# Softmax weights on one engine, a shorter cross attention pipeline, and an expert scatter that adds in memory

## The chip, the core and the metric

The kernel runs on one core of a Trainium2 chip. The metric is the device time of one execution in microseconds (us). TensorE does the matmuls, VectorE (DVE), ScalarE (ACT) and GpSimd (POOL) the elementwise work, SyncE (SP) issues most of the transfers, POOL the indirect ones.

## The reference

`x` and `ctx` have 16 sequences of 64 tokens with 256 features. Two layers follow each other, each an attention and a feed-forward part, both with a residual:

```
x = x + sigmoid_attention(layernorm(x), ctx)
x = x + moe0(layernorm(x))             # top 2 of 8 experts, hidden 176
x = x + cross_attention(layernorm(x), ctx)
x = x + block(layernorm(x))            # causal attention, then the top 2 of 8 experts, hidden 896
```

The change touches the third line and the end of the fourth. Cross attention:

```
Q = query @ Wq.T + bq;  K = key_value @ Wk.T + bk;  V = key_value @ Wv.T + bv   # 16 heads of 16
attn = softmax(einsum('bhsd,bhtd->bhst', Q, K) * scale)
ctx = einsum('bhst,bhtd->bhsd', attn, V);  return ctx @ Wo.T + bo
```

End of the block: each token has two experts with the gates softmax(top two logits):

```
for e in range(E):
    ye = silu(ht @ w1[e]) * (ht @ w3[e]) @ w2[e]
    out = out + we[:, None] * ye
return out.reshape(Bx, Sx, Dx) + residual
```

## The kernel before

The 1024 tokens are 8 tiles of 128 (two sequences each), X in SBUF the whole time. Each engine has its own instruction list, written out by hand, and semaphores between them; an engine works strictly in its list's order. There are five stages: sigmoid attention, dense mixture (`b_`), cross attention (`c_`), causal attention with routing (`d_`, `e_`), experts (`f_`).

**Cross attention.** Queries and keys are projected for pairs of tiles (L466 on TensorE, bias by ScalarE, L896), x is turned for a pair (L460, copied L902), values for a pair (L490, L911). POOL makes the keys block-diagonal with a mask (`c_kbds`, L1585). Then, per tile t: scores (L544) into the two banks `psc`; VectorE's `c_shift`: maximum (L1301) and subtraction into a buffer `e_c` (L1303); ScalarE's exp in place (`c_exps`, L922); VectorE's `c_sums`: sums (L1307), reciprocal (L1309), and heads 0 to 7 times the reciprocal (L1311), while POOL's `c_weights` does heads 8 to 15 (L1591). TensorE turns the weights (`c_turn_attn`, L555), ScalarE copies them (L918), TensorE multiplies with the values (L567), ScalarE adds a bias (L928), TensorE projects (`c_outs`, L575), VectorE adds to X (L1331). POOL adds the output bias to X (`c_bases`, L1595) and computes the normalisation of x for later tiles (L1542, L1544), whose statistics and application are VectorE's (L1096, L1105).

The loop runs over s = 0 to 10. In iteration s TensorE does the scores of s and turns the weights of s - 2; the outs are those of s - 3. So three `e_c` buffers are in use. In the same stage the weights of the next one are split into a high half (ScalarE, L935) and the rest (VectorE, L1281): pieces of 512 columns in s = 1, 2, of 1024 in s = 3 to 6, the others at the end.

**Experts.** Every token is written twice, in sorted order, into `slots` in memory: an expert's rows are contiguous, a row is 256 features and one word, 2 * token + k. An expert tile is 128 such rows: SP loads it (L342), and, if it is the last of its kind to be wanted, the next expert's weights of 2.7 MB into one of three slots (L345). TensorE turns it and does the products (L744, L758, L767, L774). VectorE copies the result (`f_copy_y`, L1500), POOL scatters it by the word into `expert_out`, which has two rows per token (`send`, L1672), and waits until it has landed before it takes the next tile's words (L1667).

At the end SP loads `expert_out` (2 MB, L357), VectorE adds the two rows of each token, times its gates, to X (L1527, 16 instructions), and SP stores (L361):

```
for t in range(NT + 1):
    for k, i, done in ((0, t, g_first), (1, t - 1, g_sum)):
        ...
        nc.vector.scalar_tensor_tensor(out=tile(X, i), in0=yk[:, i, k, :], ...
```

## Time and profile before

| | |
|---|---|
| median of 3 runs | 723.66 us (723.08 to 725.19) |
| the profiled execution | 723.27 us, its span 721.5 us |
| mean granted TensorE clock | 0.95 of full speed |
| TensorE busy | 626.5 us |
| VectorE, ScalarE, POOL busy | 365.8, 235.2, 191.9 us |
| cross attention, first shift to the next stage's first product | about 170 to 245 us |
| experts, first product to last | about 502 to 705 us |

A busy share is an average over stages with different limits; what counts for a change is which wait ends last in the stage that it touches.

### The profile page before, as it was taken

Reading aid. Unit: us, or ns where it says so; the run is one execution under the profiler, and the core shown is the slowest. Engines: PE = TensorE matmul, PEld = TensorE weight load, DVE = VectorE, ACT = ScalarE, POOL = GpSimd, SP = SyncE. Lnnn points to the kernel's source line nnn. Section 1 sums busy time; section 2 is a strip of 40 time slices with the busy share of each in tenths; the row PEclk is TensorE's granted clock in tenths of the full one; section 3 lists DMA queues with packets and bytes.
Section 4 is the critical chain, followed back from the end, with each engine's and each line's share of the span. In section 5 each row is a group of like instructions: output and inputs, shape, how many; then the busy total and the mean of one; then the engine's idle time right before and its main releaser. Section 6 shows DMA issues by size and latency. Waiting matters only on the chain.

```text
span 721.5 us, 12471 instructions
## 1 busy us (share of the span) xinstructions
PE 626.5 (87%) x4046; PEld 484.8 (67%) x4047; DVE 365.8 (51%) x822; ACT 235.2 (33%) x468; POOL 191.9 (27%) x257
## 2 busy tenths in 40 slices
PE   6798999977887679898998988883999999999990
PEld 4598999975665567786777767662566666666660
DVE  5665645535888665775966958535111111111113
ACT  3732322322565424334153242431222222222220
POOL 2200100034563244516435354323011110111010
PEclk9979999997899999999999999985999999999996
DMA  9499300007000000000000001304004444414005
GB/s 350 169 210 200 69 1 1 1 1 291 2 1 1 1 1 2 1 2 15 1 17 1 16 16 45 125 26 179 22 30 182 174 174 182 152 52 176 28 22 184
DMA packets 21168, 56.29 MB, mean 78 GB/s; under 512 B 3104, under 2 KB 16032, under 8 KB 19456
## 3 DMA queue, kind: packets, MB, share of 16 engines
q1 hardware_dynamic: 18288, 48.96, 21.4%
q0 software_dynamic: 1680, 4.60, 1.7%
q10 hardware_dynamic: 1152, 2.10, 0.8%
q8 instruction: 29, 0.48, 0.3%
q14 instruction: 19, 0.16, 0.1%
HBM read 77.36 MB, written 14.07 MB: 127 GB/s over the span
## 4 chain that ended last, share of the span: by engine, by line
PE 57%; DVE 17%; issue 10%; POOL 7%; DMA 5%; ACT 3%; SPq 1%; DVEq 0%; POOLq 0%; ACTq 0%
PE p L371 10%; PE p L758 7%; PE psc L758 7%; PE p L774 7%; POOL R L1647 6%; PE psc L371 4%; DMA WM<-in_w_f_dram 3%; PE psc L651 2%; PE p L662 2%; PE p L767 2%; DVE R_halves L1431 1%; DVE e_sb L1254 1%; DVE sums L1258 1%; PE p L385 1%; DVE mx L1251 1%
## 5 line engine op out<-in xcount | busy, mean ns | idle before, releaser
L1494 DVE TENSOR_TENSOR R<-R,psc 128x448 f32<-128x448 f32 x40 | 24.9, 621 | 123.9 <-PE psc L758 123.9
L371 PE MATMUL p<-WM_halves,xT_halves 128*128 128x352 f32 (+1 forms) x224 | 73.3, 375 | 0.0
L758 PE MATMUL p<-WM,R 128*128 (+1 forms) x160 | 68.6, 552 | 1.7 <-DMA WM<-in_w_f_dram 1.2
L758 PE MATMUL psc<-WM,R 128*128 (+1 forms) x160 | 66.7, 539 | 0.0
L774 PE MATMUL p<-WM,R 128*128 x266 | 60.5, 379 | 0.0
L774 PEld LDWEIGHTS p<-WM,R 128*128 128x128 f32 x266 | 50.5, 190 | 13.0 <-issue 7.1
L1647 POOL TENSOR_TENSOR R<-R 128x512 f32<-128x512 f32 x40 | 50.9, 1287 | 27.8 <-issue 14.8
L1050 ACT COPY R<-p 128x384 f32<-128x384 f32 (+1 forms) x39 | 20.7, 531 | 108.4 <-PE p L767 108.4
L673 PE MATMUL p<-WM_halves,R_halves 128*128 128x256 f32 x384 | 50.7, 288 | 3.1 <-DVE R_halves L1431 3.1
L673 PEld LDWEIGHTS p<-WM_halves,R_halves 128*128 128x128 f32 x384 | 47.2, 191 | 8.4 <-issue 8.4
L758 PEld LDWEIGHTS psc<-WM,R 128*128 128x128 f32 x160 | 30.5, 191 | 30.0 <-issue 30.0
L1672 POOL DMA_INDIRECT expert_out<-R,ids x19 | 18.7, 985 | 115.2 <-DVE R L1500 115.2
L1542 POOL TENSOR_SCALAR ve<-mv 128x1 f32<-128x1 f32 x32 | 6.2, 192 | 151.0 <-DVE mv L1097 150.2
L371 PE MATMUL p<-WQ_halves,xT_halves 128*128 128x512 f32 x96 | 39.8, 414 | 5.3 <-issue 2.8
L997 ACT COPY R<-p 128x512 f32<-128x512 f32 x32 | 18.7, 587 | 75.1 <-PE p L635 75.1
L371 PEld LDWEIGHTS p<-WM_halves,xT_halves 128*128 128x128 f32 x224 | 41.0, 199 | 3.1
L758 PEld LDWEIGHTS p<-WM,R 128*128 128x128 f32 x160 | 27.7, 194 | 18.1 <-issue 17.2
L371 PE MATMUL p<-WQ_halves,xTl_halves 128*128 128x512 f32 x96 | 38.3, 399 | 0.0
L635 PE MATMUL p<-cst,R 128*128 128x128 f32 x160 | 25.3, 282 | 13.3 <-POOL R L1647 13.3
L1572 POOL TENSOR_TENSOR bd<-e_sb,rsum 64x1024 f32<-64x1024 f32 x8 | 17.2, 2147 | 73.4 <-DVE rsum L1260 73.4
L1044 ACT ACTIVATE R<-p 128x448 f32<-128x448 f32 x40 | 21.8, 544 | 42.4 <-PE p L758 42.4
L371 PE MATMUL p<-WM_halves,R_halves 128*128 128x256 f32 x220 | 34.0, 292 | 0.0
(208 smaller groups left out, 1291.2 us busy)
## 6 DMA issues: line engine op xcount, KB each, us to landing
WM<-in_w_f_dram SPq DMA_DIRECT2D x21, 2688.0 KB, 10.4
slots<-cst SPq DMA_DIRECT2D x64, 128.5 KB, 8.7
WM<-in_w_qkv_dram SPq DMA_DIRECT2D x1, 3072.0 KB, 10.0
WM<-in_w_b_dram SPq DMA_DIRECT2D x1, 2816.0 KB, 15.1
R<-slots SPq DMA_DIRECT2D x21, 128.5 KB, 2.1
WQ<-in_ctx_a_dram ACTq DMA_DIRECT2D x8, 256.0 KB, 7.2
WM<-in_w_o_dram SPq DMA_DIRECT2D x1, 2048.0 KB, 14.5
WQ<-expert_out SPq DMA_DIRECT2D x8, 256.0 KB, 5.3
```

The costliest lines, as they stand in the source:

```text
L371: mm = pe.matmul(out, half(a), half(b), start=(n == 0), stop=(n == len(terms) - 1))
L635: mm = pe.transpose(bank[6 + g % 2][:, i * P:(i + 1) * P], qr[:, g * 512 + i * P:g * 512 + (i + 1) * P], ident)
L673: mm = pe.matmul(bank[1][:, 0:D], half(oT[i][:, h * P:(h + 1) * P]), half(wo_d[j][:, h, :]), start=(h == 0 and i == j), stop=(h == NH - 1 ...
L758: mm = pe.matmul(bank[2 * w + n][:, 0:HF], hsT[:, u, k * P:(k + 1) * P], WM[:, bass.ds(slot + o, HF)], start=(k == 0), stop=(k == KC - 1))
L774: mm = pe.matmul(bank[4][:, 0:D], actT_f[:, u, ch * P:(ch + 1) * P], WM[:, bass.ds(slot + KC * 2 * FF + ch * D, D)], start=(ch == 0), stop ...
L997: nc.scalar.copy(qT[:, g * 512:(g + 1) * 512], bank[6 + g % 2]).then_inc(d_qc, 1)
L1044: nc.scalar.activation(silu_f[:, n, :], bank[n][:, 0:HF], ACT.Silu).then_inc(f_silu, 1)
L1050: nc.scalar.copy(actT_f[:, u, o:o + w], bank[6 + n][:, 0:w]).then_inc(f_Tc, 1)
L1494: nc.vector.tensor_tensor(act_f[:, u, n * HF:(n + 1) * HF], silu_f[:, n, :], bank[2 + n][:, 0:HF], ALU.mult).then_inc(f_mul, 1)
L1572: nc.gpsimd.tensor_tensor(v, e_v, r, ALU.mult).then_inc(s_ng, 1)
L1647: nc.gpsimd.tensor_tensor(qr[:, g * 512:(g + 1) * 512], ra[:, g % 2, :], rb[:, g % 2, :], ALU.add).then_inc(d_radd, 1)
L1672: nc.gpsimd.indirect_dma_start(result_rows, bass.IndirectOffsetOnAxis(ap=ids[:, u:u + 1], axis=0), ys[:, u, :], None).then_inc(f_sent[u], 16)
```

## The change

What it does, part by part:

1. `c_sums` has no product any more; `c_weights` on POOL does all 16 heads in two instructions (heads 0 to 7, then 8 to 15), each of which counts `c_wP`. TensorE turns the first half after the first count, the second after the second.
2. The cross attention's loop is one step shorter: in iteration s TensorE does the outs of s - 2, turns the weights of s - 1, and does the scores of s + 1 behind the values of s - 1. Two `e_c` buffers instead of three; queries and keys have two buffers instead of one (the second in `vs`).
3. The first keys and x of the second pair are projected, turned and normalised before the loop, the keys ahead of the mixture's last down product. ScalarE's halves of the weights' split stand one iteration ahead of VectorE's.
4. A row of `slots` has one more word, the gate (`places` writes it), and the destination is the token (one row for both experts). `f_copy_y` multiplies with the gate. `send` scatters with `compute_op=ALU.add` into `summed`, into which SP has written X (with the residual) tile by tile before. At the end SP copies `summed` to the output, memory to memory, in two transfers.

```diff
-ROW = D + 1
+ROW = D + 2
-        e_c = [e_sb[:, :], R1[:, 2560:3584], R1[:, 3584:4608]]
+        e_c = [e_sb[:, :], R1[:, 2560:3584]]
@@ sync
+            def base(t):
+                sp.wait_ge(e_base, t + 1)
+                sp.dma_start(sum_rows[t * P:(t + 1) * P, :], tile(X, t)).then_inc(g_base, 16)
+            for t in range(NT - 1):
+                base(t)
             for u in range(2):
                 sp.wait_ge(e_sent[u], 32 * (NT // 2))
             sp.dma_start(hs[:, 0, :], slot_rows[0:P, :]).then_inc(f_in[0], 16)
+            base(NT - 1)
...
-            for t in range(NT):
-                sp.dma_start(yk[:, t], result_rows[2 * t * P:2 * (t + 1) * P, :]
-                             .rearrange("(p k) n -> p k n", k=2)).then_inc(g_in[t], 16)
-            for t in range(NT):
-                sp.wait_ge(g_sum, t + 1)
-                sp.dma_start(out_rows[t * P:(t + 1) * P, :], tile(X, t)).then_inc(g_out, 16)
+            half_t = T // 2
+            for i in range(2):
+                sp.dma_start(out_rows[i * half_t:(i + 1) * half_t, :],
+                             sum_rows[i * half_t:(i + 1) * half_t, :]).then_inc(g_out, 16)
@@ tensor
                 if s == NT + 1:
                     c_keys(0)
                     c_turn_x(0)
+                    c_keys(1)
...
             def c_turn_attn(t):
-                pe.wait_ge(c_wD, t + 1)
-                pe.wait_ge(c_wP, t + 1)
                 for u, free in ((0, c_atA), (1, c_atD)):
+                    pe.wait_ge(c_wP, 2 * t + u + 1)
...
             c_query(0)
+            c_turn_x(1)
             pe.wait_ge(res, 2 * NT)
+            c_scores(0)
+            for s in range(NT + 2):
+                attn = 0 <= s - 1 < NT
+                if s >= 2:
+                    c_outs(s - 2)
+                if attn:
+                    c_turn_attn(s - 1)
+                if s in (1, 3):
+                    c_keys((s + 3) // 2)
+                if s in (0, 2, 4):
+                    c_query(s // 2 + 1)
...
+                    c_values(s - 1)
+                if s + 1 < NT:
+                    c_scores(s + 1)
@@ vector
             def c_sums(t):
                 dve.wait_ge(c_exp, t + 1)
...
                 nc.vector.reciprocal(rsum[:, :], sums[:, :]).then_inc(c_rs, 1)
-                dve.wait_ge(c_rs, t + 1)
-                nc.vector.tensor_tensor(e_cv[t % 3][:, 0:NH // 2, :], e_cv[t % 3][:, 0:NH // 2, :],
-                                        over_keys(rsum)[:, 0:NH // 2, :], ALU.mult).then_inc(c_wD, 1)
...
+                link(nc.vector.tensor_copy(h2r[:, t % 2, :, D + 1], pr[:, 2 * t:2 * t + 2]))
...
-                nc.vector.tensor_copy(ys[:, u, :], bank[4][:, 0:D]).then_inc(f_ys, 1)
+                dve.wait_ge(f_ids, at(j))
+                nc.vector.tensor_scalar(ys[:, u, :], bank[4][:, 0:D], ids[:, u, 1:2].bitcast(F32), None,
+                                        ALU.mult).then_inc(f_ys, 1)
@@ gpsimd
             def c_weights(t):
                 pool.wait_ge(c_rs, t + 1)
+                for u in range(2):
+                    h = slice(u * NH // 2, (u + 1) * NH // 2)
...
+                    nc.gpsimd.tensor_tensor(e_v, e_v, r, ALU.mult).then_inc(c_wP, 1)
...
-                    result_rows, bass.IndirectOffsetOnAxis(ap=ids[:, u:u + 1], axis=0),
-                    ys[:, u, :], None).then_inc(f_sent[u], 16)
+                    sum_rows, bass.IndirectOffsetOnAxis(ap=ids[:, u, 0:1], axis=0),
+                    ys[:, u, :], None, compute_op=ALU.add).then_inc(f_sent[u], 16)
...
             for j in range(2 * T // P + 2):
+                if j == 2:
+                    pool.wait_ge(g_base, 16 * NT)
```

**How it moves instructions.** VectorE in the middle of the cross attention, tiles 3 and 4, before (L1303 is the subtraction, L1331 the addition to X, L1105 the normalisation, L1311 the weights, L1281 the split, L1301 the maximum):

```order
L1303 TENSOR_TENSOR e_sb<-psc,mx 128x1024
L1331 TENSOR_TENSOR X<-X,p 128x256
L1105 TENSOR_SCALAR xn<-X,mv,rstd 128x256
L1307 TENSOR_REDUCE sums<-e_sb 128x16
L1309 RECIPROCAL rsum<-sums 128x16
L1311 TENSOR_TENSOR e_sb<-e_sb,rsum 128x512
L1281 TENSOR_TENSOR WM_halves<-WM,WM_halves 128x1024
L1096 BN_STATS stat<-X 128x6
L1097 BN_AGGR mv<-stat 128x2
L1301 TENSOR_REDUCE mx<-psc 128x16
```

The same place in the change (L1323 is the subtraction, L1338 the addition, L1117 the normalisation, L1327 the sums, L1329 the reciprocal, L1301 now the split, L1321 the maximum):

```order
L1323 TENSOR_TENSOR R<-psc,mx 128x1024
L1338 TENSOR_TENSOR X<-X,p 128x256
L1117 TENSOR_SCALAR xn<-X,mv,rstd 128x256
L1327 TENSOR_REDUCE sums<-R 128x16
L1329 RECIPROCAL rsum<-sums 128x16
L1301 TENSOR_TENSOR WM_halves<-WM,WM_halves 128x1024
L1321 TENSOR_REDUCE mx<-psc 128x16
```

The weights are gone from VectorE, and the statistics and their normalisation are done for a tile that is further ahead.

TensorE before, one iteration of the loop (L544 scores of s, L575 outs of s - 3, L555 turning the weights and L567 values of s - 2, L466 a projection, L490 the values' projection):

```order
L544 MATMUL psc<-R 64x256 x8
L575 MATMUL p<-R 128x256 x2
L555 MATMUL p<-cst,e_sb 128x128 x8
L466 MATMUL p<-R 128x256 x4
L567 MATMUL p<-aT,XP 32x64 x16
L490 MATMUL p<-R,WQ 64x128 x16
```

In the change, one iteration (L582 outs of s - 2, L562 turning of s - 1, L469 a projection, L574 values of s - 1, L552 scores of s + 1, L497 the values' projection):

```order
L582 MATMUL p<-R 128x256 x2
L562 MATMUL p<-cst,e_sb 128x128 x8
L469 MATMUL p<-WQ,R 128x256 x4
L574 MATMUL p<-aT,XP 32x64 x16
L552 MATMUL psc<-R 64x256 x8
L463 MATMUL p<-cst,xn 128x128 x4
L582 MATMUL p<-R 128x256 x2
L562 MATMUL p<-cst,R 128x128 x8
```

The scores that the next shift needs stand behind the values of the tile before the current one.

POOL in the change, the same iterations (L1590 the key mask, L1598 the weights, L1602 the bias):

```order
L1590 TENSOR_TENSOR R<-R,cst 128x512 x2
L1547 TENSOR_SCALAR ve<-mv 128x1
L1549 TENSOR_TENSOR rstd<-ve,minus_half 128x1
L1598 TENSOR_TENSOR e_sb<-e_sb,rsum 128x512 x2
L1602 TENSOR_TENSOR X<-X,rows 128x256
```

The key mask of a later tile now stands ahead of the weights, which are two instructions instead of one.

## Rows read from the trace of the kernel before

**Rows 1.** The page: engines' busy time, share of the span, instructions.
```profile
PE 626.5 (87%) x4046; PEld 484.8 (67%) x4047; DVE 365.8 (51%) x822; ACT 235.2 (33%) x468; POOL 191.9 (27%) x257
```

**Rows 2.** Chain of waits, its last pieces: start, duration, what held it.
```profile
705.42 2.42 DMA expert_out<-R,ids
708.76 5.21 DMA WQ<-expert_out
714.00 4.84 DVE X L1527 x12
```

**Rows 3.** Timeline: first and eighth shift, the next stage's first product.
```profile
170.55 1.22 DVE L1303 TENSOR_TENSOR e_sb<-psc,mx 128x1024 f32<-128x1024 f32 x1
...
229.87 1.23 DVE L1303 TENSOR_TENSOR R<-psc,mx 128x1024 f32<-128x1024 f32 x1
...
245.30 0.47 PE L371 MATMUL p<-WQ_halves,xT_halves 128*128 128x512 f32 x1 [2.76 <-issue]
```

**Rows 4.** Busy time by stretch: PE, PEld, DVE, ACT, POOL, then clock, DMA share, GB/s.
```profile
171.80:231.10 59.30, 47.82 (x548) 35.68 (x550) 49.23 (x64) 31.94 (x58) 34.85 (x37) 0.86 0.13 55
...
206.30:214.20 7.90, 6.42 (x39) 4.64 (x40) 7.02 (x9) 4.80 (x9) 5.23 (x5) 0.78 0.01 2
```

**Rows 5.** Timeline of one softmax period: start, duration, instruction, [idle time before].
```profile
198.46 1.06 ACT L922 ACTIVATE e_sb<-e_sb 128x1024 f32<-128x1024 f32 x1 [2.59 <-DVE e_sb L1303]
...
199.55 1.22 DVE L1307 TENSOR_REDUCE sums<-e_sb 128x16 f32<-128x1024 f32 x1
...
200.81 0.25 DVE L1309 RECIPROCAL rsum<-sums 128x16 f32<-128x16 f32 x1
201.10 0.69 DVE L1311 TENSOR_TENSOR e_sb<-e_sb,rsum 128x512 f32<-128x512 f32 x1
201.14 1.55 POOL L1591 TENSOR_TENSOR e_sb<-e_sb,rsum 128x512 f32<-128x512 f32 x1 [1.09 <-DVE rsum L1309]
...
202.93 1.23 DVE L1281 TENSOR_TENSOR WM_halves<-WM,WM_halves 128x1024 fp32r<-128x1024 f32 x1 [1.14 <-ACT WM_halves L935]
...
204.62 1.19 DVE L1301 TENSOR_REDUCE mx<-psc 128x16 f32<-128x1024 f32 x1
...
205.85 1.22 DVE L1303 TENSOR_TENSOR R<-psc,mx 128x1024 f32<-128x1024 f32 x1
...
206.99 0.41 DVE L1331 TENSOR_TENSOR X<-X,p 128x256 f32<-128x256 f32 x1
```

**Rows 6.** Timeline: POOL's weights alone, a VectorE split beside POOL's weights.
```profile
213.08 1.04 POOL L1591 TENSOR_TENSOR R<-R,rsum 128x512 f32<-128x512 f32 x1
...
226.07 1.55 POOL L1591 TENSOR_TENSOR e_sb<-e_sb,rsum 128x512 f32<-128x512 f32 x1 [6.19 <-DVE rsum L1309]
226.63 2.07 DVE L1281 TENSOR_TENSOR WM_halves<-WM,WM_halves 128x1024 fp32r<-128x1024 f32 x1
```

**Rows 7.** Timeline, TensorE: scores, turning, projection, values, and scores at the lower clock.
```profile
200.35 1.09 PE L544 MATMUL psc<-R 64*64 64x256 f32 x16 [0.89 <-issue]
...
202.34 1.04 PE L555 MATMUL p<-cst,R 128*128 128x128 f32 x8
...
203.21 1.89 PE L466 MATMUL p<-WQ,R 128*128 128x256 f32 x8
...
205.04 0.65 PE L567 MATMUL p<-aT,XP 128*32 128x64 f32 x32
...
208.39 1.99 PE L544 MATMUL psc<-R 64*64 64x256 f32 x16
```

**Rows 8.** Scatter, waits of L758 for weights (us, times), and a stretch with a weight load.
```profile
DMA to landing us min/median/max: 2.4/2.4/7.9
...
  DMA WM<-in_w_f_dram: 1.2, 3
...
543.00:553.00 10.00, 9.71 (x39) 6.32 (x38) 1.67 (x3) 2.41 (x6) 1.17 (x2) 1.00 0.78 302
```

**Rows 9.** Writing `slots` in rows of 1 KB, and the output's transfers of 128 KB.
```profile
60.00:80.00 20.00, 20.00 (x143) 19.69 (x143) 9.67 (x31) 4.45 (x10) 1.68 (x4) 0.96 0.97 183
...
out_dram<-X SPq DMA_DIRECT2D x8, 128.0 KB, 2.1
```

More of the change, by code:

```diff
@@ L266, in build @@
             sem(n) for n in "f_t f_tc f_h f_silu f_mul f_T f_Tc f_y f_ys f_left f_ids".split())
-        g_in = [sem(f"g_in{t}") for t in range(NT)]
-        g_first, g_sum, g_out = sem("g_first"), sem("g_sum"), sem("g_out")
+        g_base, g_out = sem("g_base"), sem("g_out")
         LEAD = 3
@@ L473, in c_keys @@
                     pe.wait_ge(b_silu, NG0 * NT)
-                after(pe, c_qc, 2 * p)
+                elif p == 1:
+                    pe.wait_ge(c_kc, 2)
+                else:
+                    pe.wait_ge(c_qc, 2 * p)
                 c_project(1, lambda k: ctxb[:, 2 * p:2 * p + 2, D + k * P:D + (k + 1) * P], c_k)
@@ new lines, in c_copy_k, with c_copy_q @@
+            def c_copy_k(p):
+                c_copy_qk(kT_c[p % 2], KC, c_k, p, (c_kbd, 4 * (p - 1)), c_kc)
+            def c_copy_q(p):
+                c_copy_qk(qT_c[p % 2], 0, c_q, p, (c_sc, 2 * (p - 1)), c_qc)
+            c_copy_k(0)
+            c_copy_x(0)
+            c_copy_k(1)
+            c_copy_q(0)
+            c_copy_x(1)
+            c_exps(0)
+            for s in range(NT + 2):
+                if s == NT:
+                    squares(0)
+                if 0 <= s - 1 < NT:
+                    c_copy_attn(s - 1)
+                if s in (1, 3):
+                    c_copy_k((s + 3) // 2)
+                if s in (0, 2, 4):
+                    c_copy_q(s // 2 + 1)
+                if 0 <= s - 1 < NT:
+                    c_copy_cx(s - 1)
+                if s in (0, 1):
+                    for i in range(2):
+                        split(wq_high, wq_low, 8 + 2 * s + i, 512, in_wq, wq_hi)
+                if 2 <= s < 6:
+                    split(wo_high, wo_low, s - 2, 1024, in_wo, wo_hi)
+                if s in (1, 3):
+                    c_copy_x((s + 3) // 2)
+                if s % 2 == 0 and s < NT:
+                    c_copy_v(s // 2)
+                if s + 1 < NT:
+                    c_exps(s + 1)
+                if s == NT:
+                    copy_x(NT, bank[6], (c_x, NT))
+                if s >= NT - 1:
+                    for i in last_pieces[s - NT + 1]:
+                        split(wq_high, wq_low, i, 512, in_wq, wq_hi)
+                if s == NT + 1:
@@ L1225, in _ @@
                     b_muls(t1, 2)
+                if s == NT + 1:
+                    for t in (2, 3):
+                        norm_stats(2 * NT + t)
+                        c_norm(t)
                 if t2 >= 0:
@@ L1519, in _ @@
                 f_step(TILES_F + 1, ((TILES_F + 1) // 3, (TILES_F + 1) % 3), main=False)
-            dve.wait_ge(e_base, NT)
-            for t in range(NT + 1):
-                for k, i, done in ((0, t, g_first), (1, t - 1, g_sum)):
-                    if 0 <= i < NT:
-                        dve.wait_ge(*((g_first, i + 1) if k else (g_in[i], 16)))
-                        nc.vector.scalar_tensor_tensor(out=tile(X, i), in0=yk[:, i, k, :],
-                                                       scalar=pr[:, 2 * i + k:2 * i + k + 1], in1=tile(X, i),
-                                                       op0=ALU.mult, op1=ALU.add).then_inc(done, 1)
         @block.gpsimd
@@ L1595, in c_bases @@
                 nc.gpsimd.tensor_tensor(tile(X, t), tile(X, t), bo_row, ALU.add).then_inc(c_base, 1)
-            for t in range(2):
+            for t in range(4):
                 norm(2 * NT + t, (normed, 2 * NT + t - 1))
```

180 lines of the change are left out of this document (64 added, 116 removed).

## The prediction

> **What bounds the kernel now.** I read the page first [rows 1]: TensorE is busy 87% of the span, so a change of order pays only where TensorE waits. The chain of waits, in order of time, names two such places [rows 2]. From 170 to 245 us, the cross attention, it changes engine every microsecond. From 705 us there is no matmul left: a scatter of 2.42 us, loads to 714 us, 4.84 us of VectorE, a last store. Between 509 and 705 us it is an even series of matmuls, 10 us per expert tile. So I read three things: the cross attention period by period, its start and end, and what happens after the last expert product.
>
> *The period.* The eighth shift of the softmax ends at 231.10 and the first at 171.77 [rows 3]: seven periods in 59.3 us, 8.5 us each. In that window TensorE has 47.8, VectorE 49.2 and POOL 34.9 us of work [rows 4]: nobody is full, so the chain inside a period sets it. I followed tile 3 on VectorE [rows 5]: ScalarE's exp 1.06, sums 1.22, reciprocal 0.25, VectorE's half of the weights 0.69, then 1.14 us of **waiting** for ScalarE's copy (L935) before the split of 1.23, statistics, maximum 1.19, and a subtraction of 1.22. From the end of one subtraction, 198.4, to the end of the next, 207.1, that is 8.6 us.
>
> **The change, part by part.** The sum is made against the profiled execution, 723.27 us (span 721.5); the median of the runs is 723.66, 0.05% away, and counts as the same.
>
> *Softmax loop.* By the listings in the section on the change, VectorE's weights leave the loop (0.69), ScalarE's split now stands one iteration ahead of VectorE's (the wait of 1.14 goes), and what is left runs in this order: addition to X 0.41, normalisation and statistics (early iterations only), sums, reciprocal, split, shift. What is late next? I built each period from the duration of each piece:
> - first period: exp 1.1, sums and reciprocal 1.5, shift 2.46: 5.1 us. The normalisations that stood here are done before, beside the last down product.
> - second: ScalarE stands 0.9 us longer before exp 1, because its split waits for the weights that SP fetches only after the last down product. 0.9 + 1.1 + 1.5 + 2.46 and a pair of splits. The pair is 1.4 us alone, but shares with POOL: a split beside a weights product took 2.07 instead of 1.23 [rows 6]. I take 2.0, sum 8.0.
> - third: addition 0.41 (as at 206.99), normalisation and statistics up to 1.2 more, sums 1.5, splits 2.0, shift 2.46: 7.7 with gaps.
> - the last four: exp 1.1 (it covers the addition), sums 1.5, split 1.23, shift 2.46: 6.3, and 0.2 more once for a normalisation, 25.4 together.
>
> This is 46.2 us for seven periods if VectorE alone sets them. But the weights now come from POOL alone, two products of 1.04 us [rows 6], and POOL has to share with VectorE's split, which starts first: 0.69 beside 1.55 [rows 5] shows that POOL's product is longer by about the time that VectorE needs. So weights are complete 1.23 + 2.08 = 3.3 us after the reciprocal. Then TensorE turns them, projects a key or query pair, multiplies the values and does the next scores: 1.04 + 1.89 + 0.65 + 1.09 [rows 7], 4.3 with the overlap of the groups' ends. Shift 2.46 and exp, sums, reciprocal 2.6 close a loop of 12.7 us over two periods: 6.35 each. So POOL and TensorE are exactly as tight as VectorE, and no slack is left for TensorE's lower clock. The granted clock is 0.86 over the window and 0.78 in one of its periods [rows 4], and scores at the lower of its two levels took 1.99 instead of 1.09 [rows 7]. By the mean clock that costs about 2 us over the last five periods; if the groups of each second pass run at the lower level, it is 2.2 us per loop, 5.5 in all. I take **4**, nearer to the upper end, since handovers of 0.1 us at each step are not counted. Loop: 46.2 + 4 = 50.2, against 59.3: **-9.1 us**. Bounds: 46.2 (-13.1) and 59.3 (nothing).
>
> *Start of the stage.* A second key projection (1.89 us) now stands ahead of the last down product. TensorE has no wait left there after turning x, so everything behind it, the two weight loads of SP too, is **1.9 us** later. The second turn of x covers ScalarE's copy of the query. *End of the stage*: from the last shift to the next stage's first product were 14.2 us [rows 3]. The pipeline is one step shorter, but VectorE's order has normalisation after POOL's weights 7, then three splits, the addition, the RMS scaling, three splits again: I count 14.0 and book nothing.
>
> The Trainium skill ("GPSIMD Engine Reference", "Engine selection") advises VectorE for elementwise work and puts GpSimd at about half its speed with two inputs. By that rule alone each tile would lose about 0.35 us (1.04 against 0.69); the chain above says that 0.69 us leave VectorE and the 1.04 us on POOL are on the path only once in two periods.
>
> *Routing.* One VectorE copy of 128x2 per tile is added in `places`, linked, about 0.2 us with its gap. For seven tiles it stands beside projections; for the last it is on the path to the tables: **+0.2**. Seven SP writes of X (0.9 MB) are put beside the weight load issued at 485.9, where TensorE has 3 us to spare; SP is past them before it is wanted. The multiplication with the gate replaces a copy of the same shape: nothing. VectorE's added wait for `f_ids` needs the scatter of two tiles earlier: 7.9 us at worst [rows 8], 20 us are there.
>
> *Expert loop.* The scatter now adds in memory, so it also reads 131 kB. Alone nobody waits for it. But six scatters run beside a weight load that has no slack: three times TensorE waited for such a load, 1.2 us in all [rows 8]. The engines moved 302 GB/s then [rows 8]; 131 kB more are 0.43 us. Three loads pay it fully, three about 0.2: **+1.9** (bounds 0 and, if one adding scatter holds all engines for its 2.42 us, 14.5).
>
> *Tail.* Before: 16.1 us from the last scatter's issue at 705.42 to the end [rows 2]. After: the scatter, 2.42 and 1.0 for the read (between 0 and 2.1, what a transfer of that size takes on its own [rows 9]); then two copies from memory to memory, 1.05 MB. No row shows such a copy. Rows of 1 KB were written to memory at 183 GB/s with the engines' share at 0.97 [rows 9], that is 5.7 us; loads of weights ran at 302, that is 3.5. I take 5.7, because the rows are of the same size and go the same way, and 2.1 - 0.4 for what a transfer takes beside its data, 0.3 to issue. 705.4 + 3.4 + 0.3 + 1.7 + 5.7 = 716.5: **-5.0** (bounds -8.2 and, at half the rate, +0.7).
>
> The Trainium skill ("DMA: Bandwidth & Descriptors", "Anatomy of one DMA") fits a transfer as 2.0 us plus bytes at 436 GB/s. By that rule the copy is an estimated 4.4 us instead of 7.4, and the sum 3 us lower. The write rows speak against it, and no row shows a transfer whose read and write side are both in memory; rival 3 is what it would look like.
>
> Sum: -9.1 + 1.9 + 0.2 + 1.9 - 5.0 = -10.1; 723.3 - 10.1 = **713.2 us**.
>
> **The rivals.**
> 1. *POOL becomes the bound.* POOL works 34.9 us in seven periods now [rows 4], 5.0 in each. The second weights product adds up to 1.55 [rows 5] and the wait for VectorE's split 1.23, 7.8 together, 8.1 with its gaps between instructions. Six periods of 8.1 and the first of 5.1 are 53.7 instead of 50.2: 716.7 us. For: it shares with VectorE in every period. Against: 5.0 of 8.5 now.
> 2. *The clock and the handovers cost nothing*, VectorE alone sets the loop: 709.2 us. For: idle gaps of TensorE get shorter, and it was the gaps that preceded the low clock at 178 us. Against: no slack in the two-period loop.
> 3. *The copy is fast*, at the load rate of 302 GB/s or more, and adding costs no more than writing: 2.2 + 1.0 less, 710.0 us. For: nothing else runs then. Against: rows of 1 KB at 183.
> 4. *The copy is slow*, at half the rate of the write rows since each byte is read from and written to the same memory: 5.7 us more, 718.9 us.
> 5. **Slower than before:** *an adding scatter holds the engines*, so that each of the six weight loads without slack is late by its whole 2.42 us. That is 14.5 instead of 1.9: 725.8 us. It decides from 2.0 us per load, where the sum reaches no change. For: the scatter beside a load took 7.9 us instead of 2.4, so the two do share the engines. Against: a scatter is a twentieth of the load's bytes.
> 6. *The change does not do what it says*: the loop's freed time goes into waits for scores or weights and the period stays at 8.5: then -5.0 of the tail stands against 4.0 of costs: 722.3 us, 0.1% from before.
>
> **How the numbers follow.** Forecast 0.45; POOL 0.15; free loop 0.12; fast copy 0.10; slow copy 0.08; slower 0.06; nothing gained 0.04. The range 707 to 719.5 takes in all but rival 5, rival 6 and the outer ends, less than 2 in 10. About 0.3% is what a measurement of this kernel can tell from no change (2.2 us): faster 0.90, within it 0.04, slower 0.06.
>
> **What would show it.** In the changed profile: seven shift-to-shift periods of 5 and 8 us, then about 7, sum near 50; no wait of VectorE's split for ScalarE; POOL's first weights product near 2.2 us where a split starts with it, the second 1.04; the first scores near 170.0; TensorE's next stage at about 238; waits for expert weights at 3 us in all instead of 1.2; the last scatter landed in 3.4 us; the two copies in 7 to 8 us. It is wrong if POOL shows no idle time before its weights (rival 1), if the expert period beside weight loads is over 12 us (rival 5), or if the copies take over 12 us (rival 4).

## The result and the profile after

| | before | after |
|---|---|---|
| median of 4 runs | 723.37 us (722.48 to 725.19) | 698.05 us (697.14 to 700.77) |
| ratio, 95% interval | | 0.9653 (0.962 to 0.9686) |
| span of the profiled execution | 721.5 us | 696.2 us |

The change takes 25 us off. The forecast was 713.2 with a range down to 707: the direction was right, the size too small by 15 us. One execution of the kernel before, taken beside the first four experiments, lasted 3482.57 us where the six others lasted 722.09 to 724.46; it is left out of every figure below. The page of the changed kernel, busy time by engine and two of its groups (POOL's scatter, and TensorE's products that wait for expert weights):

```profile
PE 618.3 (89%) x4046; PEld 480.6 (69%) x4047; DVE 345.5 (50%) x806; ACT 234.9 (34%) x468; POOL 215.1 (31%) x265
...
L764 PE MATMUL p<-WM,R 128*128 (+1 forms) x160 | 68.7, 552 | 3.5 <-DMA WM<-in_w_f_dram 2.9
...
L1677 POOL DMA_INDIRECT summed<-R,ids x19 | 29.5, 1555 | 89.2 <-DVE R L1514 85.8
```

Beside [rows 1], POOL has 23 us more and VectorE 20 less. I cut both spans at the same events of the timelines: the end of the first and of the eighth shift, then the start of the first product of the next stage, of the last product behind the causal attention, and of the first and the last expert result on VectorE:

| piece | before | after | difference | predicted |
|---|---|---|---|---|
| to the end of the first shift | 171.8 | 171.6 | -0.2 | +1.9 |
| first to eighth shift | 59.3 | 45.9 | **-13.4** | -9.1 |
| eighth shift to the next stage's first product | 14.2 | 14.6 | +0.4 | 0 |
| causal attention, to the last L673 (after: L679) | 240.3 | 232.6 | **-7.7** | not costed |
| to the first expert result (L1500, after: L1514) | 36.6 | 36.6 | 0.0 | +0.2 |
| first to last expert result | 182.5 | 184.7 | +2.2 | +1.9 |
| last expert result to the end | 16.8 | 10.2 | **-6.6** | -5.0 |

*The loop.* The window of the changed kernel that answers to the first row of [rows 4], with the columns named there:

```profile
171.60:217.50 45.90, 39.85 (x543) 29.99 (x544) 41.26 (x52) 31.40 (x58) 36.12 (x37) 1.00 0.17 72
```

The granted clock is 1.00 where it was 0.86. VectorE fills 41.3 of 45.9 us. One late period on VectorE, from sums to sums, which answers to [rows 5]:

```profile
206.25 1.22 DVE L1327 TENSOR_REDUCE sums<-R 128x16 f32<-128x1024 f32 x1 [0.82 <-ACT R L928]
207.50 0.25 DVE L1329 RECIPROCAL rsum<-sums 128x16 f32<-128x16 f32 x1
207.67 1.16 DVE L1301 TENSOR_TENSOR WM_halves<-WM,WM_halves 128x1024 fp32r<-128x1024 f32 x1
208.89 1.22 DVE L1321 TENSOR_REDUCE mx<-psc 128x16 f32<-128x1024 f32 x1
210.15 1.22 DVE L1323 TENSOR_TENSOR e_sb<-psc,mx 128x1024 f32<-128x1024 f32 x1
211.29 0.41 DVE L1338 TENSOR_TENSOR X<-X,p 128x256 f32<-128x256 f32 x1
```

The weights and the wait of 1.14 us for ScalarE are gone; what is left stands back to back but for the wait of 0.82 for exp. From 206.25 to the next sums at 212.50 it is 6.25 us. The seven periods from shift to shift are 4.97, 7.90, 7.66, 6.25, 6.11, 6.86 and 6.11 us. In the sixth, TensorE holds VectorE up: the addition to X at 205.01 waits 0.49 us for the product of L582. It does so, and the period is 6.85 or 6.86, in all eight kernels with this loop.

*The causal attention.* Nothing in the diff is meant for it. The groups by line show what differs: VectorE's and POOL's parts of the softmax weights, written to `bd` (64 partitions each, the same work in both kernels). Before:

```profile
L1268 DVE TENSOR_TENSOR bd<-e_sb,rsum 64x1024 f32<-64x1024 f32 x8 | 19.8, 2471 | 0.0
...
L1572 POOL TENSOR_TENSOR bd<-e_sb,rsum 64x1024 f32<-64x1024 f32 x8 | 17.2, 2147 | 73.4 <-DVE rsum L1260 73.4
```

After:

```profile
L1577 POOL TENSOR_TENSOR bd<-e_sb,rsum 64x1024 f32<-64x1024 f32 x8 | 22.4, 2803 | 74.1 <-DVE rsum L1280 74.1
...
L1288 DVE TENSOR_TENSOR bd<-e_sb,rsum 64x1024 f32<-64x1024 f32 x8 | 11.4, 1429 | 0.0
```

VectorE's part fell from 2.47 to 1.43 us in the mean, 8.3 us in eight tiles, and POOL's rose. The timelines of one tile show why. Before, VectorE and then POOL:

```profile
320.18 0.25 DVE L1260 RECIPROCAL rsum<-sums 128x16 f32<-128x16 f32 x1
320.45 0.42 DVE L1444 TENSOR_TENSOR XP<-XP,p 128x256 f32<-128x256 f32 x1
...
320.66 1.91 POOL L1572 TENSOR_TENSOR bd<-e_sb,rsum 64x1024 f32<-64x1024 f32 x1 [10.94 <-DVE rsum L1260]
...
320.78 2.86 DVE L1268 TENSOR_TENSOR bd<-e_sb,rsum 64x1024 f32<-64x1024 f32 x1
```

After:

```profile
307.44 0.25 DVE L1280 RECIPROCAL rsum<-sums 128x16 f32<-128x16 f32 x1
307.61 0.39 DVE L1457 TENSOR_TENSOR XP<-XP,p 128x256 f32<-128x256 f32 x1
307.92 1.21 DVE L1288 TENSOR_TENSOR bd<-e_sb,rsum 64x1024 f32<-64x1024 f32 x1
...
307.93 2.98 POOL L1577 TENSOR_TENSOR bd<-e_sb,rsum 64x1024 f32<-64x1024 f32 x1 [11.08 <-DVE rsum L1280]
```

(The row of POOL stands between the two of VectorE, by its start.) Both engines want their part at the same moment. Whoever starts first takes its own time (1.21 or 1.91 us); the other's instruction ends about as late as if it had begun when the first was done. Before, POOL was ahead by 0.12 us; after, VectorE by 0.01 us. Over the eight tiles, VectorE took 1.2 us in two before and in seven after. Tile 1 is not among them in either kernel: POOL is ahead there by 0.02 us, and VectorE takes 2.96. The addition to XP starts 0.17 us behind the reciprocal's start instead of 0.27. VectorE is the engine that matters there, since its own next work, the rotation of the next tile's projections (L1363, at 323.57), stands behind it: from one reciprocal to the next, a middle tile takes 29.3 us before and 28.1 after. The Trainium skill ("SBUF — State Buffer", "Who interferes with whom") calls the port pair that VectorE and GpSimd share "an exclusive lock". By that rule, the trace agrees to 0.14 us: 1.91 and 1.21 one behind the other, less the 0.12 of head start, are 3.00, and 2.86 was measured.

*The end*, in the chain of waits; [rows 2] are its counterpart:

```profile
686.78 3.71 DMA summed<-R,ids
690.49 0.02 issue
690.51 0.02 POOLq L1681
```

and the timeline behind it, the copy's two issues:

```profile
690.55 1.25 SPq L363 DMA_DIRECT2D out_dram<-summed  x2
```

The scatter took 3.71 us instead of 2.42. From 690.55 to the end are 5.65 us, of which the copies take 5.21 until the second has landed (issued at 691.23, 4.5 us to landing), in place of 13.7 us of loads, additions and stores.

### The profile page after: what moved, and what is told of

The parts are those of the page before. It is cut to its first block, busy times and chain, and to the rows that moved or that the text cites. A ratio compares the mean times of both kernels' runs of the same rounds, so it can differ in the third digit from the quotient of the medians.

```text
span 696.2 us, 12461 instructions
## 1 busy us (share of the span) xinstructions
PE 618.3 (89%) x4046; PEld 480.6 (69%) x4047; DVE 345.5 (50%) x806; ACT 234.9 (34%) x468; POOL 215.1 (31%) x265
## 4 chain that ended last, share of the span: by engine, by line
PE 53%; DVE 17%; POOL 10%; DMA 9%; issue 7%; ACT 2%; SPq 1%; POOLq 0%; DVEq 0%; ACTq 0%
PE p L374 10%; PE p L764 7%; POOL R L1652 7%; PE psc L764 7%; PE p L780 7%; DMA WM<-in_w_f_dram 6%; PE psc L374 4%; PE psc L657 2%; PE p L668 2%; PE p L540 1%; DVE R_halves L1444 1%; PE p L773 1%; DMA WM<-in_w_qkv_dram 1%; DVE e_sb L1274 1%; DVE sums L1278 1%
## 5 line engine op out<-in xcount | busy, mean ns | idle before, releaser
L1677 POOL DMA_INDIRECT summed<-R,ids x19 | 29.5, 1555 | 89.2 <-DVE R L1514 85.8
L1652 POOL TENSOR_TENSOR R<-R 128x512 f32<-128x512 f32 x40 | 51.1, 1293 | 16.4 <-DVE R L1382 13.5
L679 PE MATMUL p<-WM_halves,R_halves 128*128 128x256 f32 x384 | 50.4, 287 | 3.1 <-DVE R_halves L1444 3.1
L679 PEld LDWEIGHTS p<-WM_halves,R_halves 128*128 128x128 f32 x384 | 47.1, 191 | 8.6 <-issue 8.6
L1577 POOL TENSOR_TENSOR bd<-e_sb,rsum 64x1024 f32<-64x1024 f32 x8 | 22.4, 2803 | 74.1 <-DVE rsum L1280 74.1
L374 PE MATMUL p<-WM_halves,R_halves 128*128 128x256 f32 x220 | 32.7, 284 | 0.0
L1672 POOL COPY ids<-R 128x2 uint32<-128x2 uint32 x21 | 3.9, 184 | 90.8 <-DMA summed<-R,ids 80.6
```

What stands on the lines that cost most here:

```text
L374: mm = pe.matmul(out, half(a), half(b), start=(n == 0), stop=(n == len(terms) - 1))
L679: mm = pe.matmul(bank[1][:, 0:D], half(oT[i][:, h * P:(h + 1) * P]), half(wo_d[j][:, h, :]), start=(h == 0 and i == j), stop=(h == NH - 1 ...
L1577: nc.gpsimd.tensor_tensor(v, e_v, r, ALU.mult).then_inc(s_ng, 1)
L1652: nc.gpsimd.tensor_tensor(qr[:, g * 512:(g + 1) * 512], ra[:, g % 2, :], rb[:, g % 2, :], ALU.add).then_inc(d_radd, 1)
L1677: nc.gpsimd.indirect_dma_start(sum_rows, bass.IndirectOffsetOnAxis(ap=ids[:, u, 0:1], axis=0), ys[:, u, :], None, compute_op=ALU.add).then ...
```

## The experiments

My theory after reading both traces had three parts: (A) VectorE alone sets the new loop, and TensorE's clock is full there; (B) the 7.7 us of the causal attention come from the small copy that the change adds to `places`, through who starts first; (C) the copy at the end is faster than the write rows let expect. The rivals stand in the expectations. Each kernel ran 4 times; ratios are against the kernel before on the same chip (6 or 7 executions). The last three columns, in us, are from the profiled execution, cut as in the table above.

| kernel | median us | ratio (95%) | first to eighth shift | causal attention | end |
|---|---|---|---|---|---|
| before_copy | 714.94 | 0.9888 (0.9855 to 0.9922) | 58.1 | **232.2** | 16.6 |
| after_copy_in_route | 705.75 | 0.9752 (0.9727 to 0.9777) | 46.0 | **239.6** | 10.2 |
| cross_only | 711.26 | 0.9825 (0.9798 to 0.9852) | 45.7 | 238.9 | 16.0 |
| scatter_only | 709.73 | 0.9820 (0.9793 to 0.9847) | 58.1 | 232.2 | 10.1 |
| before_weights_first | 712.94 | 0.9868 (0.9836 to 0.9900) | 58.1 | 233.5 | 16.6 |
| after_weights_first | 699.15 | 0.9663 (0.9634 to 0.9692) | 45.9 | 232.5 | 10.6 |
| after_shared_weights | 707.44 | 0.9764 (0.9735 to 0.9792) | **53.4** | 234.3 | 10.2 |
| shared_pool_waits | 700.07 | 0.9698 (0.9669 to 0.9727) | **47.2** | 234.2 | 10.5 |
| after_plain_scatter | 696.12 | 0.9616 (0.9588 to 0.9644) | 46.1 | 232.5 | 8.9 |
| copy_twice | 702.80 | 0.9740 (0.9708 to 0.9771) | 45.8 | 232.6 | 14.6 |
| direct_out | 695.63 | 0.9622 (0.9586 to 0.9659) | 45.9 | 232.5 | 8.9 |
| direct_out_nested | 693.90 | 0.9612 (0.9581 to 0.9643) | 45.9 | 232.6 | 8.5 |

**The copy in `places`, alone.**

```diff
                 link(nc.vector.tensor_tensor(pos2[:, :, :], hot[:, t, :, :], ...
+                link(nc.vector.tensor_copy(spare[:, :], pr[:, 2 * t:2 * t + 2]))
```

> The kernel before with only the 128x2 copy that the change adds to places, written into a spare tile that nobody reads. Theory 1 (who starts first): in the causal attention the copy delays VectorE's sums by about 0.15 us, its addition to XP then finds its product ready, and VectorE's part of the softmax weights starts just ahead of POOL's in tiles 2 to 6, with 1.2 us instead of 2.9. Then the causal attention takes about 233 us instead of 240.6 and the kernel about 716 us (723.4 - 7.6). Rival (the 7.6 us come from something else in the change: the addresses of h2r's wider rows, a clock, the SP queue): the stage stays at 240.6 and the kernel at 723.4 to 724.

714.94 us: an instruction of 0.17 us per tile that computes nothing of use makes this kernel 1.1% *faster* (the kernel before beside it: 723.2). The causal attention takes 232.2 us, and the instructions on `bd` look as in the changed kernel. The view by tile shows duration as min/median/max:

```profile
L1269 DVE TENSOR_TENSOR bd<-e_sb,rsum x8: 1202/1208/2955, 266.1 to 459.8; 64x1024 f32<-64x1024 f32 x8
```

**The same copy moved out of `places`.**

```diff
@@ route
+                link(nc.vector.tensor_copy(h2r[:, t % 2, :, D + 1], pr[:, 2 * t:2 * t + 2]))
                 nc.vector.tensor_tensor(cum[:, t + 1, :], cum[:, t, :], msel[:, t, :], ALU.add).then_inc(e_sel, 1)
@@ places
-                link(nc.vector.tensor_copy(h2r[:, t % 2, :, D + 1], pr[:, 2 * t:2 * t + 2]))
```

> The changed kernel with the gate's copy moved out of places into route, where VectorE afterwards waits for the scores anyway. Theory 1: sums are as early as before the change, POOL starts its part of the weights first again, VectorE's part lasts 2.9 us, the causal attention goes back to about 240 us and the kernel to about 705 us (698 + 7). Rival (something else in the change made the stage faster): 698, the stage at 233. In between if only some tiles flip.

705.75 us, as theory 1 had it. The computation is the changed kernel's, one instruction stands elsewhere, and POOL is first again:

```profile
L1288 DVE TENSOR_TENSOR bd<-e_sb,rsum x8: 1204/2874/2958, 256.2 to 456.9; 64x1024 f32<-64x1024 f32 x8
```

**The two halves of the change.** Parts 1 to 3 without part 4, and part 4 without the others.

> Only the cross attention's parts of the change (1 to 3), with the old scatter, the old rows and the old end. Theory 1: the loop's 13.4 us and nothing else, 710 us, and the causal attention at 240.6 us since places has no copy. Rival (the stage behind runs faster since the cross attention leaves its engines in another state): 702.5, the causal attention at 233.

> Only part 4 of the change (gate in the row, adding scatter, copy at the end), with the old cross attention. Theory 1: the causal attention -7.6, experts +2.2, end -6.6: about 711.4 us, and the first to the eighth shift of the cross attention still 59.3 us at a granted clock of 0.86. Rival: -4.4 alone, 719 us, the causal attention at 240.6. The two kernels' gains of cross_only and this one should add to 25.3.

711.26 and 709.73: they take 11.9 and 13.5 us off the kernel before (723.2 beside them), together 25.4 against the change's 25.3. The causal attention's gain goes with part 4, where the copy is. The rival, an after-effect of the cross attention on the stage behind it, falls.

**VectorE's weights ahead of its addition to XP**, in the kernel before and in the changed one:

```diff
                     softmax_sums(t1)
+                    softmax_weights(t1)
                 if attn:
...
-                if main:
-                    softmax_weights(t1)
```

> The kernel before with VectorE's part of the causal softmax weights ahead of its addition to XP, nothing else. Theory 1: VectorE starts first in all eight tiles (1.2 us each instead of 2.47 in the mean), the causal attention takes 232.6 us instead of 240.6, the kernel 716 us. Rival (only the 0.15 us of later sums, not the order on the shared path, made the difference): 723.8.

> The changed kernel with VectorE's part of the causal softmax weights ahead of its addition to XP, so that it follows the reciprocal directly in every tile. Theory 1: VectorE starts first in all eight tiles, mean 1.2 us instead of 1.43 (tile 1 changes from 2.96 to 1.2), the causal attention is about 1.5 us shorter, 696.5 us. Rival: the addition to XP, now 1.2 us later, holds up the routing of the tile or TensorE's next projection, and the kernel stays at 698 or becomes slower, up to 8 x 1.2 = 9.6 us if every tile pays.

In the kernel before 712.94, 9.7 us less than the kernel before beside it (722.65), and VectorE is first in all eight tiles:

```profile
L1268 DVE TENSOR_TENSOR bd<-e_sb,rsum x8: 1216/1217/1219, 264.9 to 457.9; 64x1024 f32<-64x1024 f32 x8
```

So the order alone does it, without the copy. The stage accounts for 6.8 of the 9.7 us; the rest lies mostly ahead of it, in the first shift and the loop (0.8 and 1.2 us in the profiled executions), whose code is the same. In the changed kernel tile 1 changed too, but the stage stayed at 232.5 and the time at 699.15 against 698.05. From reciprocal to reciprocal, tile 1 takes 27.5 instead of 28.5 us, and each of the five tiles behind it 0.2 us more than in the changed kernel; I put that down to the addition, which now comes later. The expected 1.5 us were not there.

**The weights shared again**, the title's part of the change undone:

```diff
@@ c_sums
+                nc.vector.tensor_tensor(e_cv[t % 2][:, 0:NH // 2, :], e_cv[t % 2][:, 0:NH // 2, :],
+                                        over_keys(rsum)[:, 0:NH // 2, :], ALU.mult).then_inc(c_wD, 1)
...
@@ c_turn_attn
-                    pe.wait_ge(c_wP, 2 * t + u + 1)
+                    pe.wait_ge((c_wD, c_wP)[u], t + 1)
@@ c_weights
-                for u in range(2):
+                for u in (1,):
```

> The changed kernel with the cross attention's weights shared again: VectorE heads 0 to 7, POOL heads 8 to 15. If VectorE's own work sets the loop, its 0.69 us comes back in each of seven periods, less what POOL's shorter product no longer takes from VectorE's split (2.07 for the pair): loop 46 + 4 = 50, kernel 702 us. Rival (the chain through POOL's two products and TensorE sets it, as my sum had it): the chain gets 1.0 us shorter, the loop stays at 46 or less, 697 to 698.

The loop grew to 53.4 us, more than either theory had. It also says what parts 2 and 3 of the change do without part 1: 59.3 us became 53.4 (58.1 in the other kernels with the old loop). The timelines of VectorE and POOL show where the rest is:

```profile
206.80 0.25 DVE L1329 RECIPROCAL rsum<-sums 128x16 f32<-128x16 f32 x1
207.09 0.69 DVE L1331 TENSOR_TENSOR e_sb<-e_sb,rsum 128x512 f32<-128x512 f32 x1
...
207.14 1.55 POOL L1601 TENSOR_TENSOR e_sb<-e_sb,rsum 128x512 f32<-128x512 f32 x1 [2.52 <-DVE rsum L1329]
...
207.70 2.07 DVE L1301 TENSOR_TENSOR WM_halves<-WM,WM_halves 128x1024 fp32r<-128x1024 f32 x1
```

VectorE's product ends at 207.78, POOL's, which has been pending since 207.14, goes first, and VectorE's split lasts 2.07 instead of 1.16. In the changed kernel the split starts 0.17 us behind the reciprocal's start, ahead of POOL. So VectorE's half costs 0.69 and, in a late period, 0.91 more in the split. To test this, POOL waits for the split:

```diff
@@ c_weights, on top of the shared weights
                 pool.wait_ge(c_rs, t + 1)
+                if t in (1, 2):
+                    pool.wait_ge(wq_lo, 2 * t)
+                elif 3 <= t < 7:
+                    pool.wait_ge(wo_lo, t - 2)
```

> after_shared_weights, and POOL waits with its half of the weights until VectorE has done the split of that iteration. There the loop took 53.4 us (7.7 in a late period against 6.2 of the change), 0.8 more per period than VectorE's product of 0.69. Theory 1 (who starts first): VectorE's split came 0.6 us after POOL's product had started and lasted 2.07 instead of 1.16; now it lasts 1.16 again, six periods are 0.9 us shorter, less a little that the later weights cost TensorE: loop 48 to 49, kernel about 702.5 us. Rival (the lower granted clock, 0.90 in that loop, or TensorE's chain makes the period): the split is shorter but the loop stays at 53 or grows, since the weights come later: 707 to 710.

47.2 us: POOL starts 2.3 us behind the reciprocal instead of 0.3, and everything gets faster. The late period:

```profile
201.39 0.69 DVE L1331 TENSOR_TENSOR e_sb<-e_sb,rsum 128x512 f32<-128x512 f32 x1
202.00 1.22 DVE L1301 TENSOR_TENSOR WM_halves<-WM,WM_halves 128x1024 fp32r<-128x1024 f32 x1
...
203.36 1.04 POOL L1605 TENSOR_TENSOR e_sb<-e_sb,rsum 128x512 f32<-128x512 f32 x1 [3.16 <-DVE WM_halves L1301]
```

Four splits are 0.85 us shorter (2.07 to 1.22), two pairs 1.4 us (2.67 to 1.28): 6.2 us, the whole difference between 53.4 and 47.2. TensorE's clock and its idle time went with the loop. With shared weights it was idle 9.5 of 53.4 us, its granted clock 0.90:

```profile
174.20:227.60 53.40, 43.90 (x544) 32.94 (x545) 49.16 (x58) 31.58 (x59) 33.60 (x30) 0.90 0.15 62
```

with POOL kept waiting it was idle 6.7 of 47.2 us, and the clock was 1.00:

```profile
172.20:219.40 47.20, 40.49 (x549) 30.72 (x550) 43.04 (x59) 32.02 (x59) 24.99 (x30) 1.00 0.16 67
```

Of the change's 59.3 to 45.9, giving the weights to POOL *alone* is therefore worth only 1.3 us beyond keeping POOL behind VectorE. Two effects stand against each other in it. In `shared_pool_waits` VectorE has its product of 0.69 again: the first period is 0.8 us longer than the change's, and the last four, 6.88 us each, are 0.55 longer in the mean. The two periods with pairs of splits are 0.7 to 0.95 shorter, since the change's own pairs (2.08 against 1.28) and one of its normalisations (1.09 against 0.41) still stand beside POOL. By the Trainium skill's advice ("GPSIMD Engine Reference", "Engine selection"), VectorE for elementwise work, half the weights on VectorE should have been the better choice, by 0.35 us per tile at the durations measured here. The traces do not agree: the loop took 53.4 us so, 47.2 with POOL kept behind VectorE, and 45.9 with POOL alone.

**Overwriting instead of adding.** `compute_op=ALU.add` is taken away; the kernel leaves out the sum over a token's two experts and the residual.

> The changed kernel with a scatter that overwrites instead of adding: it leaves out the sum over a token's two experts and the residual. If the adding itself costs the 2.2 us of the expert loop (issue 1.55 instead of 0.98 us on POOL, landing 3.7 instead of 2.4) then the experts take 198.1 us again and the end is 1.3 us shorter: 694.5 us. Rival (the wider rows, the seven writes of X or the different spacing of the loads cost it): experts at 200.3, 696.8 us.

696.12. The view of the scatter's line in the changed kernel, and its time to landing:

```profile
L1677 POOL DMA_INDIRECT summed<-R,ids x19: 1543/1552/1620, 502.6 to 686.8; - x19
...
DMA to landing us min/median/max: 3.6/3.8/10.5
```

and without the add:

```profile
L1677 POOL DMA_INDIRECT summed<-R,ids x19: 967/967/983, 503.2 to 686.0; - x19
...
DMA to landing us min/median/max: 2.4/2.4/7.7
```

Adding costs 0.58 us at POOL's issue, and 1.4 us from issue to landing in the median; the end of the kernel pays 1.2 us of it. In the expert loop the experts took 183.3 us instead of 184.7, which looks like theory 1. But over all profiled executions it isn't: with an adding scatter they took 181.9 to 184.9 us (nine kernels, mean 183.7), without 182.3 to 184.3 (five, mean 183.1). `cross_only`, which adds nothing, had 184.3. The difference of 0.6 us is smaller than the spread of 3.

**The copy at the end, twice.**

```diff
+            for i in range(2):
+                sp.dma_start(again_rows[i * half_t:(i + 1) * half_t, :],
+                             sum_rows[i * half_t:(i + 1) * half_t, :]).then_inc(g_out, 16)
...
```

> The changed kernel with the copy from memory to memory done twice (the second time into a tensor that nobody reads), four transfers issued one behind the other. The single copy of 1.05 MB took 5.65 us with its issue. If bytes set it, at 183 GB/s as the write rows of before had it, 5.7 us more; if it ran at the loads' rate of 302 GB/s, 3.5 us more: 701.5 us; if mostly a fixed part, under 2 us more: 700 us.

702.80, the end 4.4 us longer, although its last scatter took 0.24 us less to land. From the first copy's issue to the last one's landing are 9.86 us, in place of 5.21. So another 1.05 MB costs 4.65 us here, 1.05 MB / 4.65 us = 225 GB/s, between the write rows' 183 and the loads' 302 [rows 8, 9]. The first 1.05 MB took 5.21 us, 0.6 on top of such a rate.

**Without the copy.** The residual is written to the output itself, and the scatters add there; `direct_out` has also the order of `after_weights_first`, `direct_out_nested` the changed kernel's.

```diff
-                sp.dma_start(sum_rows[t * P:(t + 1) * P, :], tile(X, t)).then_inc(g_base, 16)
+                sp.dma_start(out_rows[t * P:(t + 1) * P, :], tile(X, t)).then_inc(g_base, 16)
...
-            sp.wait_ge(f_left, count - 2 + LEAD)
...
-                    sum_rows, bass.IndirectOffsetOnAxis(ap=ids[:, u, 0:1], axis=0),
-                    ys[:, u, :], None, compute_op=ALU.add).then_inc(f_sent[u], 16)
+                    out_rows, bass.IndirectOffsetOnAxis(ap=ids[:, u, 0:1], axis=0),
+                    ys[:, u, :], None, bounds_check=T - 1, oob_is_err=False, compute_op=ALU.add).then_inc(f_sent[u], 16)
```

> As after_weights_first, and the residual is written to the output itself, into which the scatters add (padding rows, whose number is beyond the last row, are dropped by a bounds check); no copy at the end. Theory: the end shrinks from 10.2 us to the last scatter alone, 0.8 + 3.7 = 4.5 us, so 5.7 us less than after_weights_first: 690.8 us. Rival: a checked scatter costs more to issue or to land than 1.55 and 3.7 us, and 19 of them give it back in the expert loop.

> direct_out with the changed kernel's order in the causal attention, and POOL's last conditional steps nested, so that the first one not taken leaves them all. In direct_out the last scatter had landed at 687.5 us and POOL's last copy was done at 688.1, yet the span ended at 692.1. Theory: those 4 us are POOL's branches past steps not taken; nested they shrink to about 1, and the kernel takes 692.5 us. Rival: the 4 us are what any end of the kernel takes behind its last scatter: 695.6 us.

695.63 and 693.90 us: a gain of 2 to 4 us on the changed kernel (2.2 and 3.0 by the ratios), not 5.7. The last rows of the nested one's chain:

```profile
684.87 3.12 DMA out_dram<-R,ids
...
688.15 0.19 POOL ids L1663
```

The span ends at 692.1, 3.8 us later, and 4.0 later without nesting. So the rival holds: POOL's branches take 0.8 us there, nested 0.5. What fills the rest is in the trace, POOL's last step, a DRAIN at the end of the program; nested, and in the changed kernel:

```profile
L81 POOLq DRAIN  x1: 3021/3021/3021, 688.8 to 688.8; - x1
```

```profile
L83 POOLq DRAIN  x1: 2935/2935/2935, 691.6 to 691.6; - x1
```

It lasts 2.94 us in the other twelve kernels too. In the changed kernel the copy lies over it. From the landing of the last scatter to the end are 5.69 us there and 4.10 in `direct_out_nested`, so the copy cost only 1.6 us of its 5.65. The intervals of these two kernels and of the change overlap: `direct_out_nested` has the lowest median, but 0.9612 (0.9581 to 0.9643) against 0.9653 (0.962 to 0.9686) does not show that it is faster than the change.

## Why the prediction was wrong

**Softmax loop, -9.1 predicted, -13.4 measured.** The two parts of this step fared differently. *"46.2 us for seven periods if VectorE alone sets them"* was right: 45.9, and 45.7 to 46.1 in each of the eight kernels with this loop and POOL's weights. Its pieces too: 5.1, 8.0, 7.7 and 25.4 us measured 4.97, 7.90, 7.66 and 25.33, and 2.0 for a pair of splits beside POOL measured 2.08. *"I take 4"* for clock and handovers was wrong by all of 4. I had the mean clock of the *old* loop, 0.86, and laid it on a loop with shorter gaps; the granted clock of the new one is 1.00. The rows had the hint, rival 2 named it (0.12): the low clock came behind gaps of TensorE, and the change shortens them (idle 11.5 of 59.3 us before, 6.1 of 45.9 after). The two-period chain through POOL and TensorE, 12.7 us by my sum, is near the 13.0 of the two periods in which TensorE did hold VectorE up (shift ends at 198.40 and 211.37), but it held VectorE up by 0.49 us, not by 4. Rival 1, POOL as the bound, fell: POOL is busy 36.1 of 45.9 us. And 1.2 us more of the difference is the old loop's: in the profiled execution it took 59.3, in three other kernels with the same code 58.1.

**Start of the stage, +1.9 predicted, -0.2 measured.** The second key projection is there and does take 1.9 us at the full clock. One thing that differed is the clock under the last down product. In the timelines of the kernel before and of the changed one:

```profile
159.70 5.69 PE L371 MATMUL p<-WM_halves,R_halves 128*128 128x256 f32 x33
```

```profile
159.39 1.89 PE L469 MATMUL p<-WQ,R 128*128 128x256 f32 x8
160.93 4.30 PE L374 MATMUL p<-WM_halves,R_halves 128*128 128x256 f32 x33
```

I first took this for a gain of the change: the projection restores the clock for the product behind it. `cross_only` and `scatter_only` refute that. With the projection, it went

```profile
160.09 3.47 PE L466 MATMUL p<-WQ,R 128*128 128x256 f32 x8
163.00 4.61 PE L371 MATMUL p<-WM_halves,R_halves 128*128 128x256 f32 x33
```

and without it

```profile
160.48 4.22 PE L374 MATMUL p<-WM_halves,R_halves 128*128 128x256 f32 x33
```

Behind the same gap, 2.83 us in the ten kernels with the projection, seven executions had the full clock and three, for a part of the products at least, the low one; behind 3.48 us, in the four without, two and two. The other thing is a wait ahead of it, which the sum took as unchanged. Ahead of the turning of x (L460, L463) TensorE waits for VectorE's normalisation, which before met POOL's key mask:

```profile
157.99 3.08 POOL L1585 TENSOR_TENSOR R<-R,cst 128x512 f32<-128x512 f32 x3
158.12 1.06 DVE L1105 TENSOR_SCALAR xn<-X,mv,rstd 128x256 f32<-128x256 f32 x1 [1.01 <-POOL rstd L1544]
```

and in the changed kernel does not, since the masks there start at 162.71:

```profile
158.43 0.41 DVE L1117 TENSOR_SCALAR xn<-X,mv,rstd 128x256 f32<-128x256 f32 x1 [1.00 <-POOL rstd L1549]
```

It takes 1.06 us in all four kernels without the projection and 0.41 in all ten with it. Compared at the full clock, the size of the term can be read: from the start of the first key projection to the end of the first shift are 17.44 or 17.45 us in the seven kernels with it, 16.44 and 16.45 in the two without. So it is +1.0 us: 1.65 for the projection with its overlap, less 0.65 for the normalisation. The rest up to -0.2 is the execution: the low clock made the same stretch 17.92 in the profile of before, and 0.3 us came from ahead of it.

**Causal attention, nothing predicted, -7.7 measured: the step that failed most.** It reads: *"Routing. One VectorE copy of 128x2 per tile is added in `places`, linked, about 0.2 us with its gap. For seven tiles it stands beside projections."* I priced the instruction and asked what hides it, and put the stage itself at nothing; I did not look at the two engines that race for the shared path 2.7 us behind it. The runs show -7.7 us in its place. The row of VectorE's weights with a mean of 2.47 us, beside 1.2 in two of the tiles, was in the trace of before. Four experiments agree (`before_copy`, `after_copy_in_route`, `scatter_only`, `before_weights_first`). That 0.10 us less between reciprocal and addition is what tips it is read off the rows. Why it is less is argued, not tested by itself: before, TensorE's last product behind the attention, for which the addition waits, ends at 320.41, 0.02 us ahead of the reciprocal's end; in the changed kernel, where the sums come later, it ends 0.15 us ahead of it (307.54).

**Expert loop, +1.9 predicted, +2.2 measured.** The agreement is luck. The adding scatter's effect here is 0.6 us in the mean, against a spread of 3 between executions, and so not shown; TensorE waited 0.6 to 3.0 us for weights in kernels with it, 1.0 to 2.3 in kernels without. Rival 5, an adding scatter that holds the engines (14.5 us), is excluded.

**Tail, -5.0 predicted, -6.6 measured.** The landing of the last scatter, 2.42 + 1.0, measured 3.71. The copies, *"I take 5.7, because the rows are of the same size and go the same way"*, with 2.0 around them 7.7 us, measured 5.65: a marginal rate of 225 GB/s, and less around it (0.6 to landing, 0.4 to the end of the program). Rival 3 had a copy 2.2 us faster at the load rate, which is near it; its other half, an add that costs nothing, is not so (3.71 against 2.42). The Trainium skill's fit ("DMA: Bandwidth & Descriptors", "Anatomy of one DMA"), 2.0 us plus bytes at 436 GB/s, gave an estimated 4.4 us for it, where 5.21 passed to landing: 0.8 us too little, where my reading of the write rows gave 2 us too much. The page gives that fit for transfers that GpSimd issues, which the prediction did not say; these are issued by SP. Its marginal rate is nearly twice the 225 that the doubled copy shows.

The sum: the forecast of -10.1 against -25.3. Of the 15 us, 7.7 are the causal attention, 4 the clock in the loop, about 2 the start, 1.6 the tail. About 1 us each of what the profiles show for the loop and for the start is chance of the two profiled executions.

## What to carry to other kernels

Where VectorE and GpSimd work at the same time, look for the instruction whose duration has two values (1.21 and 2.86 here; 0.41 and 1.06 at the start of the cross attention): which one it gets is decided by who starts first, by as little as 0.01 us, and any small edit upstream can turn it. Fix that order by hand, the critical engine first: one line moved in the kernel before gives 1.3%, and making POOL wait for a split gave 6 of the 53 us of the loop with shared weights. And cost a TensorE clock from what the new stage's gaps will be, not from the mean clock of the old one.

## What the runs showed that I had not expected

- A useless VectorE copy of 0.17 us per tile makes the kernel 8.2 us faster (714.94 against 723.2).
- Behind a TensorE gap of 2.8 to 3.5 us the same 33 products took 4.22 to 5.69 us from one execution to the next.
- A scatter that adds costs POOL 1.55 us to issue instead of 0.97, and lands in 3.8 instead of 2.4 us.
- Copying 1.05 MB from memory to memory in two transfers took 5.65 us, another 1.05 MB 4.65 us.
- With no transfer behind the last scatter, the span still ran 3.8 us past POOL's last instruction on data; a DRAIN of 3.02 us on POOL fills most of it.
